# First-chunk eviction between the two sets of exponentials, output weights made mid-item, first unit's chunks ahead of an accumulate

### What does this kernel compute?

```python
x = x + 0.5 * ffn(layernorm(x))          # base product plus gated low-rank experts
# attention on h = layernorm(x)
w(codes, scales) = (codes - 8) * repeat(scales, 128, axis=0)
q, k, v = h @ w(q), h @ w(k), h @ w(v)   # 32, 8, 8 heads of 128
q, k = rope(q), rope(k)
p = softmax(q k^T / sqrt(128) + causal)  # per sequence, per head
x = x + (p v) @ w(o)
x = x + 0.5 * ffn(layernorm(x))
```

### Which lines change?

On ACT the first unit's first chunk is evicted between the first and the second set of exponentials, instead of after the first two heads of the second set. The high part of the output weights is made after the multiplications by the inverse sums, before the transposed probabilities are read, instead of at the item's end; the conversions of unit codes stay at the end. On DVE the first unit's chunks stand ahead of the first accumulate into x, and the scaling of the output weights comes after the second inverse instead of at the item's end.

```diff
@@ ACT, item(i)
                 exps(i, 0, range(REP))
-                exps(i, 1, range(0, 2))
                 if a is not None:
                     first_chunk(a)
-                exps(i, 1, range(2, REP))
+                exps(i, 1, range(REP))
...
                 normalise(i, 1, range(2, REP))
+                for piece in ready_in(i):
+                    if piece[0] == "o":
+                        ready(*piece)
                 if last:
                     root(ROOTS1, 0, 4)
                 p_hi(i, 0)
...
-                for kind, g, k in ready_in(i):
-                    ready(kind, g, k)
+                for piece in ready_in(i):
+                    if piece[0] != "o":
+                        ready(*piece)
@@ DVE, item(i)
                 row_max(i, 1)
                 inverse(i, 0)
+                if a is not None:
+                    chunks(a)
                 if i:
                     accumulate(i - 1, 0)
-                if a is not None:
-                    chunks(a)
                 inverse(i, 1)
+                for kind, g, k in ready_in(i):
+                    dequant(kind, g, k)
...
                 out_lo(i, 1)
-                for kind, g, k in ready_in(i):
-                    dequant(kind, g, k)
```

### What does the profiler show before the change?

One profiled execution on the slowest core, in us unless ns is written; L12 is line 12 of the kernel. 1 busy time (PEld: TensorE's weight loads), 2 busy tenths in 40 slices (PEclk: granted clock), 3 DMA queues, 4 the chain that ended last, 5 costly groups with the idle time before them and its releaser, 6 DMA issues.

```text
span 1520.5 us, 20495 instructions
## 1 busy us (share of the span) xinstructions
PE 1381.6 (91%) x6784; PEld 1105.1 (73%) x6784; DVE 1125.1 (74%) x2030; ACT 882.1 (58%) x2328; POOL 662.3 (44%) x524
## 2 busy tenths in 40 slices
PE   6996599999999999999999999999999999998998
PEld 5884477777777777777777777777777777776887
DVE  6776577777777777777777777777777777777564
ACT  5663465665565556555665566556655665666441
POOL 0002555455555555545555545455555555561000
PEclk9998899999999999999999999999999999999999
DMA  6000222212221222121221222122122221220011
GB/s 214 29 0 21 76 63 63 70 35 63 70 63 35 63 70 70 35 63 45 68 56 49 63 70 56 49 63 67 52 49 63 70 56 49 56 56 8 15 47 51
DMA packets 49577, 85.99 MB, mean 57 GB/s; under 512 B 7616, under 2 KB 8512, under 8 KB 49472
## 3 DMA queue, kind: packets, MB, share of 16 engines
q1 hardware_dynamic: 49472, 84.68, 20.6%
HBM read 38.52 MB, written 4.19 MB: 28 GB/s over the span
## 4 chain that ended last, share of the span: by engine, by line
PE 51%; DVE 27%; ACT 15%; issue 5%; POOL 1%; DMA 1%; DVEq 0%; SPq 0%; POOLq 0%; ACTq 0%
PE ps L435 10%; PE ps L352 8%; PE ps L354 8%; PE ps L353 8%; PE ps L437 8%; ACT probs L630 7%; DVE qT L864 6%; DVE kT L864 5%; DVE nmax L891 4%; DVE ps L888 4%; PE ps L474 4%; DVE oT_lo L750 3%; ACT qT L623 2%; ACT oT_hi L547 2%; PE ps L467 2%
## 5 line engine op out<-in xcount | busy, mean ns | idle before, releaser
L435 PE MATMUL ps<-xT_hi,codes 128*128 128x512 f32 x768 | 328.8, 428 | 87.7 <-ACT qT L623 86.3
L864 DVE SCALAR_TENSOR_TENSOR qT<-ps,qks,qT 128x512 f32<-128x512 f32 x384 | 287.9, 750 | 105.0 <-ACT qT L623 77.5
L995 POOL TENSOR_TENSOR qT<-qT,cosq 128x512 f32<-128x512 f32 x128 | 165.3, 1292 | 354.7 <-DMA swap<-qT 354.7
L437 PE MATMUL ps<-xT_lo,codes 128*128 128x512 f32 x768 | 302.4, 394 | 0.0
L435 PEld LDWEIGHTS ps<-xT_hi,codes 128*128 128x128 f32 x768 | 144.8, 189 | 177.0 <-ACT qT L623 130.6
L630 ACT ACTIVATE probs<-ps,nmax 128x128 f32<-128x128 f32 (+1 forms) x512 | 209.8, 425 | 78.1 <-DVE nmax L891 78.1
L352 PE MATMUL ps<-w_hi,oT_hi 128*128 128x512 f32 (+1 forms) x544 | 232.0, 426 | 0.9 <-DVE oT_lo L750 0.9
L354 PE MATMUL ps<-w_lo,oT_hi 128*128 128x512 f32 (+1 forms) x544 | 216.2, 397 | 0.0
L547 ACT ACTIVATE oT_hi<-ps 128x512 fp32r<-128x512 f32 (+1 forms) x144 | 86.1, 598 | 223.8 <-PE ps L354 184.3
L353 PE MATMUL ps<-w_hi,oT_lo 128*128 128x512 f32 (+1 forms) x544 | 215.7, 397 | 0.0
L640 ACT ACTIVATE probs<-probs,rinv 128x128 f32<-128x128 f32 (+1 forms) x512 | 194.1, 454 | 19.5 <-DVE rinv L895 19.5
(11 more groups left out here) (95 smaller groups left out, 2424.4 us busy)
## 6 DMA issues: line engine op xcount, KB each, us to landing
swap<-qT SPq DMA_DIRECT2D x256, 128.0 KB, 2.3
raw<-qkv_codes SPq DMA_DIRECT2D x48, 256.0 KB, 2.9
raw<-o_codes SPq DMA_DIRECT2D x32, 256.0 KB, 2.9
scl<-o_scales SPq DMA_DIRECT2D x32, 256.0 KB, 3.4
swap<-kT SPq DMA_DIRECT2D x64, 128.0 KB, 2.3
out<-x SPq DMA_DIRECT2D x8, 512.0 KB, 2.8
x<-x_in SPq DMA_DIRECT2D x1, 2560.0 KB, 13.2
qT<-f_weights SPq DMA_DIRECT2D x8, 256.0 KB, 6.0
```

What stands on the lines that cost most here:

```text
L435: pe.matmul(bank_of(f), codes[:, u, c, :], xT_hi[:, duo, c, :], start=True, stop=False, skip_group_check=True)
L437: pe.matmul(bank_of(f), codes[:, u, c, :], xT_lo[:, duo, c, :], start=False, stop=True, skip_group_check=True).then_inc(p_done, 1)
L864: dve.scalar_tensor_tensor(out=to, in0=bank_of(FILL[n, c]), scalar=scale_of(n, c), in1=to, op0=ALU.mult, op1=ALU.add).then_inc(ev_done, 1)
L995: pool.tensor_tensor(q, q, cos[:, :].unsqueeze(1).to_broadcast([P, 2, S]), ALU.mult).then_inc(cosm_done, 1)
```

### How long did it take before?

| | |
|---|---|
| time, median of 3 runs | 1524.44 us (1516.91 to 1525.95) |
| profiled execution, its own time | 1522.28 us |
| its span in the profile | 1520.5 us |
| granted TensorE clock, mean share of full | 0.985 |
| PE busy | 1381.6 us (91%) |
| DVE busy | 1125.1 us (74%) |
| ACT busy | 882.1 us (58%) |
| POOL busy | 662.3 us (44%) |
| chain that ended last | PE 51%, DVE 27%, ACT 15%, issue 5% |

### Faster or slower?

New time over old: 0.9417, so faster.

| | before | after |
|---|---|---|
| time, median of 4 runs | 1522.9 us (1516.91 to 1525.95) | 1435.41 us (1430.23 to 1439.12) |
| ratio, 95% interval | | 0.9417 [0.9392, 0.9442] |
| span of the profiled execution | 1520.5 us | 1432.4 us |
| its granted clock | 0.985 | 0.988 |

A forecast was written before the change was run, and what follows sets the result against it. PE, 91% busy, was taken to bound the kernel, its one large wait being for ACT's read of unit a's first chunk. Of 76.1 us, 60 kept: 1524.4 - 60 = about 1464 us, range 1440 to 1495 in 8 of 10 cases.

The forecast's parts named there:

- of 76.1 us I take 60 as kept: At unit a's fourth chunk, 61 PE waits for ACT's read of the first total 76.1 us; 60 us would be saved.
- The costs: Output weights' scaling and rounding, about 1.3 us on two engines, moved mid-item; may delay reading the probabilities a few tenths.
- The danger named, late weights or late inverse sums: Mid-item, DVE, ACT and PE stall 1.5 us in each of 64 items, about 1540 us; over 1% slower: 0.04.

### Why was the prediction too cautious?

The forecast was 1464 us, in a range of 1440 to 1495; measured were 1435.41 us. The main cause is the one forecast: TensorE (PE) works through its list in order, and the fourth chunk of the first projection unit of an item (unit a) needs the PSUM bank that ScalarE (ACT) frees by reading the first chunk. That read stood two heads of exponentials too late in all items, and behind the output weights' scaling and rounding as well in 28 of 64. With the read moved alone the kernel took 1456.24 us, 63 us less than before; with the weights moved alone 1495.02 us, 24.5 us less; with both 1436.36 us (these three against 1519.56 us for the kernel before on their chip); with the whole change 1435.41 us. PE's wait for that read fell from 86.3 to 8.4 us.

- **What failed: "of 76.1 us I take 60 as kept".** The prediction let 16 us come back at the transposes of the probabilities, because ScalarE's own work per item shrinks less than PE's. Nothing came back: that wait is 1.7 us in the trace before and 1.7 us after, and 75.5 of the 76.1 us are gone. The 16 us are more than half of the 28.6 us by which the forecast missed. The step had the place wrong and the pace of ScalarE too.
  - *The place.* Ahead of the transposes PE needs another bank of ScalarE: the fourth chunk of the item's second unit (unit b) waits until ScalarE has read that unit's first chunk, and on ScalarE only two multiplications stand between this read and the end of the probabilities. In the median item of all six kernels that were traced, PE starts the transposes of the second half 0.26 us behind the last of these multiplications. So a late ScalarE shows at unit b. It did so when PE's list alone was changed and ScalarE's left as it was: there unit b's fourth chunks waited 36.8 us, and the transposes 1.7 us. After the change unit b waits 0.6 us, once.
  - *The pace.* ScalarE came to unit b sooner as well, because in the plain items it now evicts unit a's chunk in the time in which it had idled for the second row maxima (0.96 us in one of them), and because unit b's first chunk, for which it waits, comes sooner from a PE that no longer stalls. It was idle for the first chunks of all units 67.5 us before and 94.3 us after, so PE sets the pace. At the second unit of every other item no such room is left: 16.2 us of that idle time before, 1.9 us after.
- **The sum had two terms missing.** The long wait near the start shrank by 2.4 us too (10.2 to 7.8 us; 9.5 us in two more traces of the kernel before). And a listed wait is less than what it costs: from the third chunk's last matmul to the fourth chunk is 1.85 us before (724.95 to 726.80, with a wait of 1.47 us) and 0.26 us after (770.53 to 770.79), so 1.59 us are saved where 1.47 are listed; 0.12 us in 61 items make about 7 us, an estimate from this one pair of items. The Trainium skill's page "Perfetto Trace Analysis" (Tensor Engine Instruction) says that a matmul's end is computed from its size and not observed; the 0.12 us between list and cost agree with that.
- **TensorE's clock gave some 3 to 6 us more, by estimate.** The traced executions have a mean granted clock of 0.985 before and 0.988 after. At equal clock the change saves 1515.0 - 1432.4 = 82.6 us (both at 0.988) or 1522.2 - 1437.3 = 84.9 us (both at 0.984), by the spans of single executions; the rest of the 88.1 us, 5.5 or 3.2 us, goes with the clock. With the 7 us that the list of waits leaves out it accounts for about the 11.6 us by which PE's busy time fell.
- **The costs were read rightly.** The moved rounding was put at a few tenths, in the 0.46 us that ScalarE idles for the transposes. The times that it idles there fell from 62 to 34, by just the 28 items with weights, and the weights moved alone brought a gain (24.5 us) and no cost that shows.
- **The danger named, late weights or late inverse sums, did not come.** Putting the accumulate behind the chunks is neither good nor bad: without that part the time is 1436.36 us, ratio 0.9449 against 0.9417, with intervals that overlap.
- **What stays open** is whether the third part, on VectorE, brings any of the three thousandths between those ratios.

### What carries over to other kernels?

When an engine with an ordered list waits for a buffer that a less busy engine frees, look at what stands ahead of the freeing instruction in that engine's list: here two heads of exponentials (0.92 us) and weight work that nobody needed yet. Moving both took 83 us of 1520 (1519.56 to 1436.36 us), and the engine that they stood on was 58% busy. Move the freeing to where its input arrives, into a gap in which the engine waits anyway, and the work without a deadline into another gap. Reordering the waiting engine alone is not the same: it won 35 us, and the lateness came out at the next buffer and at GpSimd's rotation. Before writing off a part of a wait as "it will come back elsewhere", find the next place at which the waiting engine needs the other one, here the second unit's bank and not the transposes, and look at whether the other engine, at that place, itself waits for the first: ScalarE did, and so came sooner when PE did.

### What did the runs show of the hardware?

TensorE's granted clock fell to half in short stretches inside a loop in which PE was 93% busy. Around one of them in the trace before (length, busy us of PE, weight loads, DVE, ACT, POOL, granted clock, DMA share, GB/s):

```profile
726.80:728.50 1.70, 1.48 (x8) 1.03 (x9) 1.50 (x2) 0.95 (x5) 1.70 (x2) 1.00 0.00 0
728.50:731.90 3.40, 3.40 (x10) 2.62 (x9) 1.41 (x3) 2.47 (x7) 0.27 (x1) 0.51 0.34 77
731.90:735.00 3.10, 3.10 (x17) 2.38 (x16) 1.59 (x3) 1.49 (x3) 2.64 (x3) 0.99 0.00 0
```

and PE's matmuls into it:

```profile
726.80 0.50 PE L435 MATMUL ps<-xT_hi,codes 128*128 128x512 f32 x1 [1.47 <-ACT qT L623]
...
729.21 0.63 PE L352 MATMUL ps<-w_hi,oT_hi 128*128 128x512 f32 x1
729.64 0.63 PE L353 MATMUL ps<-w_hi,oT_lo 128*128 128x512 f32 x1
...
732.09 0.39 PE L353 MATMUL ps<-w_hi,oT_lo 128*128 128x512 f32 x1
732.31 0.39 PE L354 MATMUL ps<-w_lo,oT_hi 128*128 128x512 f32 x1
```

From 728.5 to 731.9 us the clock is at its 1.2 GHz level, and matmuls start 0.43 us apart in place of 0.22, in a stretch with no wait of its own; before it PE had come out of a wait of 1.47 us, and in the item before out of one of 1.77 us (at 707.50). All five stretches of this trace begin within 2 us after a wait of 1.47 to 1.84 us. Three traces of the kernel before, whose longest waits of this kind in the loop are 1.84 to 2.72 us, have five, eight and seven of them between 200 and 1250 us. Five traces of edited kernels, one of them with 57 us of such waits left but none above 1.16 us, have none there. Behind 1250 us these five have none to three of them ahead of the span's end; the two of the kernel after lie beside its two longest waits there, both of another kind, of 3.32 us (at 1252) and 2.32 us (at 1318), and with the eviction's place alone changed a wait of 2.32 us (at 1341) has none beside it. Most long waits are not followed by one (26 waits of 1.4 us or more between 200 and 1250 us of the first trace, five stretches), so the traces show that they go together and not what decides. The Trainium skill's page "TensorE: Matmul & The Clock Gate" (What's actually happening) says that the clock is set by how busy PE has been recently; the traces agree so far.
